# Building attention stacks by way of a DRAM scratch, not by 24 direct copies

**Profiler page.** The page is one execution under the profiler, slowest core; times in us unless marked ns, Lnnn a source line. Parts: engine busy times, 40 slices in busy tenths (PEclk is TensorE's granted clock), DMA queues, the critical chain, the costliest instruction groups (busy, mean ns, idle before and its releaser), DMA issues.

```text
span 1491.4 us, 19196 instructions
## 1 busy us (share of the span) xinstructions
PE 1421.1 (95%) x6752; PEld 883.0 (59%) x6752; DVE 841.3 (56%) x889; ACT 576.3 (39%) x790; POOL 379.9 (25%) x288
## 2 busy tenths in 40 slices
PE   6899999999999998999989999899999999999988
PEld 5655467554675456745666455665556555575635
DVE  5456754457644576346763477535774367644653
ACT  4334532355324542245322453234442344423433
POOL 5112331222412234022341132412323123231212
PEclk9999999999999999999999999999999999999989
DMA  6412333223232222322223132331323313231220
GB/s 208 122 47 63 88 96 86 53 64 92 86 93 54 70 70 86 102 56 78 65 83 103 44 80 63 93 93 43 85 57 99 88 43 86 69 100 45 51 64 29
DMA packets 75542, 115.26 MB, mean 77 GB/s; under 512 B 19759, under 2 KB 19887, under 8 KB 75464
## 3 DMA queue, kind: packets, MB, share of 16 engines
q1 hardware_dynamic: 75208, 113.82, 27.8%
q10 hardware_dynamic: 256, 0.26, 0.1%
HBM read 55.02 MB, written 8.41 MB: 43 GB/s over the span
## 4 chain that ended last, share of the span: by engine, by line
PE 74%; DVE 15%; issue 4%; ACT 4%; SPq 1%; POOL 1%; DMA 1%; DVEq 0%; ACTq 0%
PE pv L566 17%; PE sc L464 16%; PE gb L358 13%; PE gb L360 12%; PE gb L359 12%; DVE mx L930 4%; PE dn L513 2%; DVE x_s L821 2%; DVE den L890 2%; DVE xres L866 2%; DVE xres L863 1%; ACT num L627 1%; ACT den L626 1%; PE pv L534 1%; SPq L242 1%
## 5 line engine op out<-in xcount | busy, mean ns | idle before, releaser
L930 DVE TENSOR_REDUCE mx<-sc 128x2 f32<-128x1024 f32 x256 | 301.6, 1223 | 346.6 <-PE sc L464 346.5
L692 ACT ACTIVATE probs<-sc 128x1024 f32<-128x1024 f32 x256 | 258.7, 1024 | 279.2 <-PE sc L464 272.2
L566 PE MATMUL pv<-probs,v_sb 128*32 128x512 f32 x1024 | 270.0, 606 | 0.3 <-ACT probs L692 0.3
L570 PE MATMUL dn<-probs,cst 128*32 128x512 f32 x1024 | 270.2, 606 | 0.0
L464 PE MATMUL sc<-kst,qst 97*128 97x512 f32 x512 | 179.7, 435 | 5.0 <-DVE mx L930 5.0
L464 PEld LDWEIGHTS sc<-qst,kst 98*128 98x128 f32 x512 | 81.5, 189 | 170.2 <-issue 161.6
L464 PE MATMUL sc<-qst,kst 98*128 98x512 f32 x512 | 176.9, 437 | 2.6 <-DMA qst<-negm 2.6
L739 POOL TENSOR_TENSOR wblk<-raw,wblk 128x512 fp32r<-128x512 f32 x92 | 123.7, 1348 | 192.2 <-ACT wblk L598 191.6
L464 PEld LDWEIGHTS sc<-kst,qst 97*128 97x128 f32 x512 | 92.2, 190 | 81.0 <-issue 55.6
L750 POOL TENSOR_TENSOR q_lo<-q_f,q_hi 128x512 fp32r<-128x512 f32 x32 | 42.0, 1312 | 274.1 <-ACT q_hi L602 274.1
L890 DVE RECIPROCAL den<-den 128x512 f32<-128x512 f32 x32 | 107.1, 3346 | 0.3
(11 more groups left out here) (135 smaller groups left out, 2727.0 us busy)
## 6 DMA issues: line engine op xcount, KB each, us to landing
raw<-in_w_blk SPq DMA_DIRECT2D x64, 256.0 KB, 2.8
qst<-q_hi SPq DMA_DIRECT2D x256, 64.0 KB
kst<-k_hi SPq DMA_DIRECT2D x256, 64.0 KB
raw<-in_Tt SPq DMA_DIRECT2D x32, 256.0 KB, 3.1
raw<-in_seqT SPq DMA_DIRECT2D x32, 256.0 KB, 2.7
qst<-q_lo SPq DMA_DIRECT2D x128, 64.0 KB
kst<-k_lo SPq DMA_DIRECT2D x128, 64.0 KB
out_t<-xres SPq DMA_DIRECT2D x32, 256.0 KB, 3.4
```

Of the source, the lines that this page charges most:

```text
L566: pe.matmul(pv[row:row + DH, :], v_sb[:, c, P * g + row:P * g + row + DH], probs[:, t % 2, j], start=(c == 0), stop=(c == C - 1), tile_pos ...
L570: mm = pe.matmul(dn[row:row + DH, :], ones, probs[:, t % 2, j], start=(c == 0), stop=(c == C - 1), tile_position=(0, row))
L692: act.activation(probs[:, t % 2], sc[t % 2][:, :, :], ACT.Exp, scale=SCALE).then_inc(probs_ready, 1)
L930: dve.tensor_reduce(mx[:, c, h0:h0 + 2], sc[t % 2][:, :, :], AX.X, ALU.max).then_inc(red_ready, 1)
```

**Starting point.**

| what | value |
|---|---|
| median of 3 runs | 1493.45 us (1492.88 to 1493.97) |
| profiled execution: time / span | 1493.22 us / 1491.4 us |
| TensorE (matmul) busy | 1421.1 us, 95% |
| VectorE / ScalarE / GpSimd busy | 841.3 / 576.3 / 379.9 us |
| mean granted TensorE clock | 0.995 |
| DMA: moved by SyncE's queue | 113.82 MB, 27.8% of 16 engines' span |
| direct copies into the stacks | 768 issues of 64 KB, each about 0.59 us of SyncE's queue |
| first matmul of the maxima in image 0 | 69.0 us |
| SyncE's fills of the first two stacks in image 0, followed by the loads of Wo | 46.1 to 64.9 us |
| longest single wait of TensorE for the copy of `negm` into the stack | 2.6 us, once |

**Task.**

```python
x = x + einsum('bij,bjk->bik', T[steps - 1], x)          # layer 0
x = x + einsum('bnh,boh->bno', x, W1[subject]) + b1      # layer 1
# layer 2: queries from the side input, keys from side input and x
q = (query @ Wq + bq)      # 16 heads of 32
k = (key @ Wk + bk)
score_prev = einsum('bhqd,bhkd->bhqk', q, k[:, :, :l1]) * SCALE
score_self = (q * k[:, :, l1:]).sum(-1, keepdims=True) * SCALE
weights = softmax(concatenate([where(mask, score_prev, -inf), score_self], -1))
attn = weights[..., :-1] @ v[:, :, :l1] + weights[..., -1:] * v[:, :, l1:]
x = x + attn @ Wo + bo
x = x + einsum('bti,bio->bto', x, W3[cat]) + b3          # layer 3
```

**Change tried.** The stacks are no longer copied from the tiles. Each group's tiles are written whole (256 KB, six writes, with the part that a stack holds twice written twice) to a DRAM scratch laid out by slot, query or key, head, place in the stack, channel. When the three writes of a stack have been received (`q_kept`, `k_kept`), one read of 96 rows x 4 heads x 512 columns (768 KB) brings the stack. The rows of mask and maximum are filled as before.

```diff
--- before.py
+++ after.py
@@ -102,6 +102,7 @@
         idx = sb("idx", [1, 3, B], I32)
         len_i = sb("len_i", [B, 1], I32)
         len_f = sb("len_f", [B, 1])
+        qk_rows = nc.dram_tensor("qk_rows", (2, 2, HG, 3, DH, D), F32, kind="Internal").ap()
         masks = nc.dram_tensor("masks", (B + 1, D), F32, kind="Internal").ap()
 
 
@@ -132,6 +133,7 @@
         b1_in, b3_in = sem("b1_in"), sem("b3_in")
         q_ready, qhi_ready, q_split = sem("q_ready"), sem("qhi_ready"), sem("q_split")
         prod_ready, vself_ready, v_ready = sem("prod_ready"), sem("vself_ready"), sem("v_ready")
+        q_kept, k_kept = sem("q_kept"), sem("k_kept")
         khi_ready, k_split = sem("khi_ready"), sem("k_split")
         qst_in = [sem(f"qst_in{s}") for s in range(2)]
         kst_in = [sem(f"kst_in{s}") for s in range(2)]
@@ -184,10 +186,10 @@
 
 
         def q_filled(i, g):
-            return 16 * ((2 * i + g // 2 + 1) * 3 * HG + (1 if g % 2 else i + 1))
+            return 16 * (2 * i + g // 2 + 1 + (1 if g % 2 else i + 1))
 
         def k_filled(i, g):
-            return 16 * ((2 * i + g // 2 + 1) * 3 * HG + i + 1 + (1 if g % 2 else i + 1))
+            return 16 * (2 * i + g // 2 + 1 + i + 1 + (1 if g % 2 else i + 1))
 
         def cols(m):
             return slice(P * m, P * m + P)
@@ -235,12 +237,14 @@
                     else:
                         load(flat(w1_blk[bass.ds(s, 1), m]), raw_w1(i, m), w3_lo, C * (i - 1) + m + 1)
 
-            def fill(stack, s, parts, filled):
-
-                for n, part in parts:
-                    for h in range(HG):
-                        sp.dma_start(stack[DH * n:DH * n + DH, s, h].bitcast(F32),
-                                     part[DH * h:DH * h + DH, :].bitcast(F32)).then_inc(filled, 16)
+            def keep(which, s, src, places, ready, count, kept):
+                sp.wait_ge(ready, count)
+                for t in places:
+                    sp.dma_start(qk_rows[s, which, :, t], src[:, :].bitcast(F32)).then_inc(kept, 16)
+
+            def stack(dst, which, s, filled):
+                sp.dma_start(dst[0:ROW_MASK, s].bitcast(F32),
+                             qk_rows[s, which].rearrange("h t d n -> (t d) h n")).then_inc(filled, 16)
 
             def fill_row(stack, row, s, source, filled):
 
@@ -254,9 +258,10 @@
                     sp.wait_ge(x2_sum, C * (i + 1))
                 if g == 0 or g == 1 and isinstance(i, int) and i == 0:
                     fill_row(qst, ROW_MASK, s, masks[B:B + 1, :], qst_in[s])
-                fill(qst, s, ((0, q_hi), (2, q_hi)), qst_in[s])
-                sp.wait_ge(q_split, G * i + g + 1)
-                fill(qst, s, ((1, q_lo),), qst_in[s])
+                keep(0, s, q_hi, (0, 2), qhi_ready, G * i + g + 1, q_kept)
+                keep(0, s, q_lo, (1,), q_split, G * i + g + 1, q_kept)
+                sp.wait_ge(q_kept, 48 * (G * i + g + 1))
+                stack(qst, 0, s, qst_in[s])
 
             def fill_k(i, g):
                 s = g % 2
@@ -264,10 +269,10 @@
                     fill_row(kst, ROW_MASK, s, masks[bass.ds(i, 1), :], kst_in[s])
                 if g == 0 or g == 1 and isinstance(i, int) and i == 0:
                     fill_row(kst, ROW_MAX, s, masks[B:B + 1, :], kst_in[s])
-                sp.wait_ge(khi_ready, G * i + g + 1)
-                fill(kst, s, ((0, k_hi), (1, k_hi)), kst_in[s])
-                sp.wait_ge(k_split, G * i + g + 1)
-                fill(kst, s, ((2, k_lo),), kst_in[s])
+                keep(1, s, k_hi, (0, 1), khi_ready, G * i + g + 1, k_kept)
+                keep(1, s, k_lo, (2,), k_split, G * i + g + 1, k_kept)
+                sp.wait_ge(k_kept, 48 * (G * i + g + 1))
+                stack(kst, 1, s, kst_in[s])
 
             def load_seq(i, kc):
                 load(flat(seqT[bass.ds(i, 1), kc]), raw_seq(i, kc), w1_lo, C * i + kc + 1)
```

**Forecast.** TensorE was taken to bound the kernel, busy 1421.1 of 1491.4 us. Maxima up to 2.5 us earlier in image 0 and perhaps 0.5 us from earlier loads of x gave about 3 us less: 1490.4 us, range 1484 to 1502.

**Outcome.** Slower: a run takes 23.4% more time than it did.

The kernel takes 1842.93 us (median of 4 runs, 1841.07 to 1847.05) against 1493.62 us: the ratio is 1.234, with a 95% interval of 1.232 to 1.237. That is 349 us more, or 10.9 us in each of the 32 groups. The profiled execution took 1842.72 us, with a span of 1840.9 us.

The account below looks back on a forecast made before the run.

Parts of the forecast that it names:

- A whole-tile write is received after 3.4 us: In each group, a 256 KB write of a tile to the scratch was taken to be received after 3.4 us.
- k_hi is already written when k_lo comes: In each group, only k_lo's write remains, going out at about 448.4; the stack arrives about 458, some 4 us to spare.
- A read of 768 KB in 5 to 6 us: The read bringing a whole stack from the scratch, estimated from a 256 KB read that lands after 2.8 us.
- the doubled bytes of the stacks find room: DMA, at 27.8% of its engines, was said to have room for the doubled bytes of the stack copies.
- The earlier load of Wo in image 0: With fewer SyncE copies ahead, Wo lands some 6 us earlier and VectorE starts its maxima up to 2.5 us earlier.
- The opposite way: Late large read or crowded negm copy: TensorE waits about 0.8 us per group, 1518 us; slower by over 0.2%: chance 0.23.

**Why the prediction was wrong.**

The forecast was about 3 us less; the change cost 349 us. It had two causes, each shown by a run that removes it, and with both removed nothing of the 349 us is left.

**The main cause: each whole-tile write used 4 of 16 DMA engines.** The scratch is laid out head, place, channel, column, so that the DRAM side of a write is a pattern of 4 x 32 x 512 and its slowest dimension has 4 entries. The DMA share was 0.25 while three writes ran, and they were received 11.3 us after the first was issued. With the scratch laid out so that the same six writes walk 128 rows, everything else kept, the share was 0.82, they were received after 3.4 us, and the kernel took 1561.5 instead of 1842.9 us: about 280 of the 349 us. With the layout kept and each write cut into one of 32 rows per head it took 1576.7 us; cut into halves of 2 x 32 rows the share fell to 0.13 and it took 2333.3 us. So neither the bytes, nor the way over DRAM, nor the addresses explain it. The arithmetic fits: in the trace a 2 KB packet of these writes takes 84 ns in the median and 100 ns in the mean (the first are slower), so the 384 packets of a stack take 384 x 100 ns / 4 = 9.6 us on 4 engines. From the first issue to the first packet it takes about 1.2 us more, and from the last packet to the next issue 0.3 us: 11.1 of the 11.3 us.

The Trainium skill states this rule, on the page "DMA: Bandwidth & Descriptors", section "Why a DMA increments its semaphore by 16 and not by 1": a copy is spread over the largest number of engines, up to 16, that divides the slowest dimension of both of its patterns. Here these are 4 and 128, so 4 engines, and the trace agrees (0.25).

**The second cause: the large read of the query stack held up the small copy of the maxima.** The 768 KB read was issued shortly before the 8 KB copy that TensorE needs for the second scores of the group before. With the relaid scratch one such copy, issued 0.13 us behind the read, took 5.98 us, and TensorE waited 47.3 us for these copies in all (23.9 us in the change itself); their first packets started up to 5.1 us after the issue, against 1.1 to 1.5 us in the kernel before. With the relaid scratch and one wait that lets the copy go first, the kernel took 1493.5 us against 1493.9 before: the other 69 us. By the same page of the Trainium skill, section "Queues, rings and completion order", an engine with work from several queues takes turns between them, packet by packet, by which a small copy whose work has reached the engines should pass soon. In this trace its first packet came up to 5.1 us after its issue, and for such a pair the measurement decides. Where on its way the copy stood meanwhile was not tried: whether this speaks against the rule, or the copy had not yet reached the engines, stays open.

**What TensorE's clock adds.** In the change TensorE stood still for 5 to 11 us ahead of the first scores of each of the 32 groups, and in all 32 the granted clock was 0.50 when the matmuls began again. TensorE's busy time grew by 71.5 us, which is part of the 349 us: the matmuls of the first scores took 500 ns in the mean instead of 435, those of the exponentials' sums 651 instead of 606. With both causes removed the mean clock is 0.996 and the 71.5 us are gone (1420.1 us busy, 1421.1 before), so this is a consequence and no third cause.

Step by step:
- "A whole-tile write is received after 3.4 us" was the step that failed. It was read from the output's write, which has the same 256 KB, but walks 128 rows of one block; three writes to the scratch measured 11.3 us from the first issue to the receipt of the last. The bytes were compared, and not the shape. With 128 rows in the scratch too, three writes took 3.4 us.
- "k_hi is already written when k_lo comes" failed with it: SyncE waits in program order, so the keys' writes started only after the queries' were received, and the stack of the keys was whole only after both.
- A read of 768 KB in 5 to 6 us was nearly right (5.9 and 6.1 us in two groups). That the doubled bytes of the stacks find room was right: with both causes removed the kernel moved 165.55 MB, before 115.26, and it cost nothing.
- The earlier load of Wo in image 0 came out the other way: the first maximum started at 82.17 us instead of 72.08. With both causes removed it starts at 69.25 us, 2.8 us earlier than before and near the forecast 2.5, but that kernel's time shows no gain (ratio 1.000, 0.999 to 1.0009). It also holds the reads of the query stacks back, so whether the 3 us are lost there or were never to be had at the end of the chain is not shown.
- The opposite way was named, a late read or a crowded copy of the maxima, but priced at 25 us. The crowded copy alone was worth 69 us: in the profiled execution with the relaid scratch (1570.2 us) there were 47.3 us of waits for it, and at the lower clock TensorE's busy time was 31.7 us longer (1452.8 against 1421.1), which the price left out. The writes were not suspected at all.

**What to carry to other kernels.**

Price a DMA by its pattern and not by its bytes: look at the slowest dimension of both sides, and take a duration only from a transfer with the same one. A DMA share that stays at a plain fraction (4/16, 2/16) while a queue is backed up is the sign to look for. When many small transfers become one large one, ask which small, urgent copy will be issued just behind it, and let that go first.

**What the hardware showed unexpectedly.**

- One change of layout in DRAM, with equal sizes, count and bytes, moved the same three writes from 97 to 305 GB/s (DMA share 0.25 and 0.82).
- With the scratch relaid, an 8 KB copy on another queue waited up to 5.1 us for its first packet behind a 768 KB read, though its own packets took about 0.1 us each.
- In the same kernel, 20 waits of at most 2.8 us, 47.3 us in all, were enough to bring the mean granted clock from 0.995 to 0.977 and TensorE's busy time from 1421.1 to 1452.8 us.
